# Attention value products by quads of row blocks in a fused feed-forward/attention kernel

## What was changed

The value products go by quads of row blocks. For a key block, one matmul covers all query blocks of the quad that see it: 512, 384, 256 or 128 columns in place of 256 or 128. Counted from the loops, a head has 36 value matmuls in place of 60, with the same number of columns. The first quad is made in steps 5 and 6 (two key blocks each). The second is made in steps 0 to 3 of the next head's body, two key blocks a step. Both quads use one PSUM bank. The transposed rows are laid out so that a key block's cells of a quad are side by side. The second half of the output goes from step 2 to step 4 (`y_hi`, `y_lo`, `fold_squares`). The output norm is made by halves, in steps 3 and 6, in place of once in step 3. Some router tiles share memory with others.

```diff
+        DIAG = 3 * HB + 1
+        QUAD_AT = [0, DIAG + HB * HB]
+        RECT_AT = DIAG
+        PT_CELLS = 2 * DIAG + HB * HB
+        pT_hi = sb("pT_hi", [P, PT_CELLS, P], F32R)
+        pT_lo = sb("pT_lo", [P, PT_CELLS, P], F32R)
...
-        Y_BANK = (7, 6)
-        X_BANK = (6, 7)
+        Y_BANK = 6
+        X_BANK = (7, 6)
...
+        def quad_part(pT, quad, block):
+            first = max(0, block - quad * HB)
+            at = RECT_AT + HB * block if block < quad * HB else QUAD_AT[quad] + HB * first
+            return pT[:, at:at + HB - first, :].rearrange("p a t -> p (a t)"), first * P
...
# ScalarE, body
-                    if prev and t == 2:
+                    if prev and t == (4 if att else 2):
                         y_hi(i - 1, 1)
...
-                    if prev and att and t == 3:
-                        y_rsqrt(i - 1, 0, slice(0, TB))
-                    if prev and not att and t in (2, 3):
-                        y_rsqrt(i - 1, t - 2, half_blocks(t - 2))
+                    if prev and t in ((3, 6) if att else (2, 3)):
+                        y_rsqrt(i - 1, int(t != (3 if att else 2)))
...
# VectorE, body
-                    if prev and t == 2:
+                    if prev and not att and t == 2:
                         fold_squares(i - 1, 1)
                         y_lo(i - 1, 1)
-                    if prev and att and t == 3:
-                        y_norm(i - 1, 1 - par, 0, (0, 1), False)
+                    if prev and att and t == 4:
+                        y_lo(i - 1, 1)
+                        fold_squares(i - 1, 1)
+                    if prev and att and t in (3, 6):
+                        y_norm(i - 1, 1 - par, int(t == 6), False)
...
# TensorE
+            def values(i, par, quad, blocks_):
+                if blocks_[0] == 0:
+                    if quad == 0:
                         pe.wait_ge(s_vlo, i + 1)
+                        need(pe, s_ylo, 2 * i)
+                    else:
+                        pe.wait_ge(s_ylo, 2 * i + 1)
+                last_row = HB * quad + HB - 1
+                pe.wait_ge(s_ptlo, NCH * i + FIRST[last_row] + blocks_[-1] // HB + 1)
+                for block in blocks_:
+                    hi, first = quad_part(pT_hi, quad, block)
+                    lo, first = quad_part(pT_lo, quad, block)
+                    for m, (a, b) in enumerate(((v_hi, hi), (v_hi, lo), (v_lo, hi))):
+                        last = pe.matmul(ps[:, Y_BANK, first:], a[:, par, block, :], b,
+                                         start=block == 0 and m == 0, stop=block == last_row and m == 2,
                                          skip_group_check=True)
...
+                    if prev and att and t == 6:
+                        sum_squares(i - 1, 1, False, xuse(i, QA) + 1 if nxt else xuse(i, QB) + 1)
...
-                    if prev and t < 2:
-                        values(i - 1, 1 - par, 3, t)
-                    if att and t > 1:
-                        values(i, par, (t - 2) // 2, t % 2, nxt)
+                    if prev and att and t < HB:
+                        values(i - 1, 1 - par, 1, range(2 * t, 2 * t + 2))
+                    if prev and not att and t < 2:
+                        values(i - 1, 1 - par, 1, range(4 * t, 4 * t + 4))
+                    if att and t in (HB + 1, HB + 2):
+                        values(i, par, 0, range(2 * (t - HB - 1), 2 * (t - HB)))
```

More of the change, by code:

```diff
@@ L86, in macaron_kernel @@
         stage_a = srow[:, HB * C:].bitcast(BF16)[:, 0:CC * J].rearrange("p (c j) -> p c j", c=CC)
-        PAIR_AT = [8, 0, 8, 0]
-        pT_hi = sb("pT_hi", [P, 14, 2 * P], F32R)
-        pT_lo = sb("pT_lo", [P, 14, 2 * P], F32R)
+        DIAG = 3 * HB + 1
[4 more added lines that the diff above has]
+        pT_lo = sb("pT_lo", [P, PT_CELLS, P], F32R)
+        UNUSED = pT_hi[:, QUAD_AT[0] + 10:QUAD_AT[0] + 12, :].rearrange("p a t -> p (a t)")
         qkv = sb("qkv", [P, TB, 3 * D])
@@ L123, in macaron_kernel @@
         cw_col = sb("cw_col", [P, P])
-        cw_row = sb("cw_row", [TB * E, P])
+        router_rows = qkv[:, :, :].rearrange("p b d -> p (b d)")[:, 20 * P:]
+        cw_row = router_rows[0:TB * E, 3 * P:4 * P]
         cw_dram = nc.dram_tensor("cw_dram", (2, E, T), F32, kind="Internal").ap()
@@ L141, in macaron_kernel @@
         HRING = 4
-        hT_hi, hT_lo = (t[:, 0:2 * HRING, :].rearrange("p a t -> p (a t)").rearrange("p (r t) -> p r t", t=BANK)
+        hT_hi, hT_lo = (t[:, RECT_AT:RECT_AT + HB * HB, :].rearrange("p a t -> p (a t)").rearrange("p (r t) -> p r t", t=BANK)
                         for t in (pT_hi, pT_lo))
@@ L168, in macaron_kernel @@
         gw = sb("gw", [P, CC, E])
-        gw2 = sb("gw2", [P, CC, P], F32R)
+        gw2 = UNUSED.rearrange("p (c k) -> p c k", c=CC)
         gb = sb("gb", [P, TB * E])
         lower = sb("lower", [P, E, E])
-        R = {n: sb("r_" + n, [P, TB * E]) for n in
-             ("z", "a", "u", "w", "lw", "d", "i", "rd", "v", "sp", "L", "mn", "s", "b")}
+        R = {n: (ysqT, router_rows)[k // 8][:, k % 8 * TB * E:(k % 8 + 1) * TB * E] for k, n in enumerate(
+            ("z", "a", "u", "w", "lw", "d", "i", "rd", "v", "sp", "L", "mn", "s", "b"))}
         R |= {"rank": R["d"], "cw": R["w"]}
@@ L178, in macaron_kernel, with y_sums @@
         PT_BANK, M_BANK = 2, 4
-        Y_BANK = (7, 6)
-        X_BANK = (6, 7)
+        Y_BANK = 6
+        X_BANK = (7, 6)
         A_BANKS, B_BANKS, G_BANK, ACC_BANK = (0, 1, 4), (2, 3, 5), 6, 6
         scores = ps[:, 0:2, :].rearrange("p a t -> p (a t)")
-        def y_sums(last_head, halves):
-            cells = slice(halves[0] * HB * CELLS, (halves[-1] + 1) * HB * CELLS)
-            return ps[:, halves[0] if last_head else X_BANK[0], cells]
+        def y_sums(last_head, half):
+            return ps[:, half if last_head else X_BANK[0], half * HB * CELLS:(half + 1) * HB * CELLS]
         s_x = [sem(f"s_x{i}") for i in range(2)]
@@ L246, in xuse, with row_part @@
             return 2 + 4 * i + pos
-        def pair_part(pT, t, b0, nb):
-            at = PAIR_AT[t // 2] + b0
-            return pT[:, at:at + nb, (t % 2) * P:(t % 2 + 1) * P]
+        def row_part(pT, t, b0, nb):
+            if t >= HB and b0 == 0:
+                return pT[:, RECT_AT:RECT_AT + HB * HB, :].rearrange("p (s t) d -> p s t d", t=HB)[:, :, t - HB, :]
+            at = QUAD_AT[t // HB] + t % HB
+            return pT[:, at:at + 3 * (nb - 1) + 1:3, :]
+        def quad_part(pT, quad, block):
+            first = max(0, block - quad * HB)
+            at = RECT_AT + HB * block if block < quad * HB else QUAD_AT[quad] + HB * first
+            return pT[:, at:at + HB - first, :].rearrange("p a t -> p (a t)"), first * P
         def chunk_bank(t, c, nb):
@@ L645, in pt_hi @@
                     act.wait_ge(s_pt, ch + 1)
-                    act.activation(pair_part(pT_hi, t, b0, nb), chunk_bank(t, c, nb), ACT.Copy).then_inc(s_pthi, 1)
+                    act.activation(row_part(pT_hi, t, b0, nb), chunk_bank(t, c, nb), ACT.Copy).then_inc(s_pthi, 1)
             def x_hi(use, half, dst, scale):
@@ L664, in y_hi, with y_rsqrt @@
                 need(act, s_fold, 2 * (h - 1) + half + 1)
-                act.activation(ysq[:, half_columns(half)], ps[:, Y_BANK[half], :], ACT.Square).then_inc(s_ysq, 1)
+                act.activation(ysq[:, half_columns(half)], ps[:, Y_BANK, :], ACT.Square).then_inc(s_ysq, 1)
                 need(act, s_pj, 4 * (h - 1) + 2 * half + 2)
-                act.activation(yT_hi[:, half_columns(half)], ps[:, Y_BANK[half], :], ACT.Copy, scale=y_scale[:, :])\
+                act.activation(yT_hi[:, half_columns(half)], ps[:, Y_BANK, :], ACT.Copy, scale=y_scale[:, :])\
                     .then_inc(s_yhi, 1)
-            def y_rsqrt(h, part, blocks):
-                act.wait_ge(s_yt, h + part + 1)
+            def y_rsqrt(h, half):
+                blocks = half_blocks(half)
+                act.wait_ge(s_yt, 2 * h + half + 1)
                 act.activation(y_ln[:, blocks], y_t[:, blocks], ACT.Ln).then_inc(s_yln, 1)
-                act.wait_ge(s_yln, h + part + 1)
+                act.wait_ge(s_yln, 2 * h + half + 1)
                 act.activation(y_f[:, blocks], y_ln[:, blocks], ACT.Exp, scale=-0.5).then_inc(s_yf, 1)
@@ L695, in body @@
                         dst, pos, scale = ((kT_hi, KB, k_scale), (qT_hi, QB, q_scale))[t]
-                        x_hi(xuse(i, pos), 1, half_of(dst, par, 1), scale)
+                        x_hi(xuse(i, pos), 0, half_of(dst, par, 1), scale)
                     if nxt and t in qk_steps(att):
@@ L929, in pt_lo @@
                     dve.wait_ge(s_pthi, ch + 1)
-                    dve.tensor_tensor(pair_part(pT_lo, t, b0, nb), chunk_bank(t, c, nb),
-                                      pair_part(pT_hi, t, b0, nb).bitcast(F32), ALU.subtract).then_inc(s_ptlo, 1)
+                    dve.tensor_tensor(row_part(pT_lo, t, b0, nb), chunk_bank(t, c, nb),
```

(65 more changed lines are left out.)

## What the kernel has to compute

```python
x = x + 0.5 * ffn(layernorm(x))      # 8 routed experts, 2 taken per row, and a shared one
x = x + attention(layernorm(x))      # T = 1024 rows, C = 256, H = 16 heads, D = 128
x = x + 0.5 * ffn(layernorm(x))

def attention(x):
    q, k = rmsnorm(x @ Wq, q_rms_w), rmsnorm(x @ Wk, k_rms_w)
    v = x @ Wv
    scores = einsum('bthd,bshd->bhts', q, k) / sqrt(D) + alibi_bias    # causal
    y = einsum('bhts,bshd->bhtd', softmax(scores), v)
    return rmsnorm(y, subln_w) @ Wproj
```

## The kernel as it stood

| | before |
|---|---|
| median of three runs | 712.32 us |
| profiled execution | 708.93 us, span 707.2 us |
| TensorE (PE) busy | 663.2 us, 94% |
| VectorE (DVE) busy | 518.8 us, 73% |
| ScalarE (ACT) busy | 461.0 us, 65% |
| share of PE in the chain that ended last | 80% |
| value products (L1196) in that chain | 14% |
| one head's body, in mid-kernel | 31.00 us |

### Profiler output for the unedited kernel

How to read it: one execution, slowest core, us unless ns; L and a number is a source line. 1 busy time by engine, 2 the same in 40 slices (tenths; PEclk the granted TensorE clock), 3 DMA queues, 4 the chain that set the end, 5 groups by cost and what they waited for, 6 DMA issues and landing times.

```text
span 707.2 us, 13641 instructions
## 1 busy us (share of the span) xinstructions
PE 663.2 (94%) x4468; PEld 620.4 (88%) x4468; DVE 518.8 (73%) x1218; ACT 461.0 (65%) x1024; POOL 311.1 (44%) x192
## 2 busy tenths in 40 slices
PE   3889987999999999999999999999999998589997
PEld 2678876989999999999999999999999997568886
DVE  6855663567787967878697787868778798866654
ACT  6444744677786776877677786867778676444442
POOL 3286525345353543635344354534544430204661
PEclk9999997999999999999999999999999999989999
DMA  6282000000010000000000000000000000106500
GB/s 199 80 247 85 1 1 22 2 23 8 24 31 9 24 7 22 7 30 22 7 22 7 22 20 17 22 7 22 7 0 7 8 1 1 48 0 193 137 31 30
DMA packets 18319, 25.78 MB, mean 36 GB/s; under 512 B 2704, under 2 KB 10096, under 8 KB 18288
## 3 DMA queue, kind: packets, MB, share of 16 engines
q1 hardware_dynamic: 18288, 25.38, 12.1%
HBM read 24.26 MB, written 1.11 MB: 36 GB/s over the span
## 4 chain that ended last, share of the span: by engine, by line
PE 80%; DVE 8%; ACT 5%; issue 3%; POOL 1%; DMA 1%; DVEq 0%; SPq 0%; ACTq 0%; POOLq 0%
PE ps L1164 19%; PE ps L1196 14%; PE ps L1145 13%; PE ps L1079 10%; PE ps L1174 8%; PE ps L1112 6%; PE ps L1234 5%; PE ps L1215 4%; PE ps L1058 1%; DVE bn L755 1%; DVE pT_lo L930 1%; DVE x L986 1%; ACT srow L633 1%; DVE srow L771 1%; DMA qT_hi<-cw_dram 1%
## 5 line engine op out<-in xcount | busy, mean ns | idle before, releaser
L930 DVE TENSOR_TENSOR pT_lo<-ps,pT_hi 128x512 fp32r<-128x512 f32 (+1 forms) x192 | 101.8, 551 | 67.9 <-ACT pT_hi L646 67.9
L462 POOL TENSOR_TENSOR sq<-qkv 128x1024 f32<-128x1024 f32 x32 | 60.7, 1897 | 156.9 <-ACT qkv L640 156.9
L640 ACT ACTIVATE qkv<-ps 128x384 f32<-128x384 f32 x128 | 62.4, 489 | 89.1 <-PE ps L1164 87.2
L1145 PE MATMUL ps<-kT,qT_hi 128*128 128x512 f32 (+3 forms) x384 | 109.3, 366 | 5.2 <-DVE qT_lo L935 3.2
L633 ACT ACTIVATE srow<-srow,neg_max 128x128 f32<-128x128 f32 (+7 forms) x128 | 99.1, 774 | 20.3 <-DVE neg_max L919 19.5
L919 DVE CUSTOM_DVE_ANT_0 srow<-ps,alibi 128x128 f32<-128x128 f32 (+7 forms) x128 | 96.3, 753 | 4.8 <-issue 4.8
L468 POOL TENSOR_TENSOR qkv<-qkv,qk_r 128x1024 f32<-128x1024 f32 x32 | 60.7, 1898 | 75.5 <-ACT qk_r L660 75.5
L646 ACT ACTIVATE pT_hi<-ps 128x512 fp32r<-128x512 f32 (+1 forms) x192 | 86.0, 482 | 9.7 <-PE ps L1174 9.2
L1196 PE MATMUL ps<-pT_hi,v_hi 128*128 128x256 f32 x320 | 90.0, 281 | 1.5 <-DVE pT_lo L930 1.5
L1164 PE MATMUL ps<-w_hi,xT_hi 128*128 128x384 f32 x256 | 89.5, 349 | 1.4 <-DVE xT_lo L779 1.4
L1196 PE MATMUL ps<-pT_lo,v_hi 128*128 128x256 f32 x320 | 89.9, 281 | 0.0
(11 more groups left out here) (149 smaller groups left out, 1705.3 us busy)
## 6 DMA issues: line engine op xcount, KB each, us to landing
raw<-w_qkv SPq DMA_DIRECT2D x16, 384.0 KB, 3.0
raw<-w_proj SPq DMA_DIRECT2D x16, 128.0 KB, 2.0
qT_hi<-cw_dram SPq DMA_DIRECT2D x8, 256.0 KB, 5.9
qT_lo<-cw_dram SPq DMA_DIRECT2D x8, 224.0 KB, 4.2
raw<-w_down SPq DMA_DIRECT2D x2, 768.0 KB, 6.7
x<-x_in SPq DMA_DIRECT2D x2, 512.0 KB, 4.1
qT_lo<-cw_dram SPq DMA_DIRECT2D x8, 128.0 KB, 3.9
qT_lo<-cw_dram SPq DMA_DIRECT2D x4, 256.0 KB, 3.9
```

The lines of the kernel that those rows point to most:

```text
L462: pool.tensor_tensor(sq[:, :, :], qk, qk, ALU.mult).then_inc(s_sq, 1)
L640: act.activation(qkv[:, tb, :], ps[:, M_BANK + tb % 2, 0:3 * D], ACT.Copy).then_inc(s_row, 1)
L930: dve.tensor_tensor(pair_part(pT_lo, t, b0, nb), chunk_bank(t, c, nb), pair_part(pT_hi, t, b0, nb).bitcast(F32), ALU.subtract).then_inc(s_ ...
L1145: last = pe.matmul(out_, a[:, par, q], b[:, par, k], start=n == 0, stop=n == 2)
```

## Timing with the edit

New time over old: 1.0692, so slower.

The changed kernel takes 760.38 us (median of four runs, 758.60 to 763.22), against 711.58 us for the kernel before (710.64 to 712.88). The ratio is 1.0692, with a 95% interval of 1.0661 to 1.0723. It is slower by 48.8 us. The direction was forecast, but the time lies above the forecast range.

What follows compares the result with a forecast made beforehand. TensorE was taken to bound the heads, with VectorE nearly as full in steps 4 to 7; bodies of 18.3 + 14.8 = 33.1 us against 31.00 gave +30 us, slightly discounted to 738 us, 8 times in 10 between 712 and 752.

Steps and rivals of the forecast that it cites:

- The saving by width: Value products on TensorE: 7.15 us a head falling to 6.65, 0.5 us a head and 8 us in 16 heads.
- The step named for it: Starts of 256-column matmuls 0.12 us apart, of 512-column ones 0.23, so about 0.01 us saved for each pair replaced.
- The length of steps 4 to 7: Steps 4 to 7 of a body, estimated at 14.8 us, with VectorE beginning late after the transposes.
- ScalarE's busy time, which was to rise: Steps 4 to 7: ScalarE, with 12.23 us there already, also gets the second half's two copies.
- the reason given for that length: Steps 4 to 7: moved output work gives VectorE about 14.3 us against TensorE's 12.1, so TensorE must wait.
- TensorE's need: TensorE's work in steps 4 to 7: loses 1.65 us of value products and needs 12.1 us.
- Steps 0 to 3: These steps take over about 1.1 us of value products, so TensorE needs 18.3 us there.
- The start of the sum: The length of a body before the change, taken as 31.00 us with TensorE busy throughout.
- The sum itself: A body takes 18.3 + 14.8 = 33.1 us in place of 31.00; 14 or 15 bodies give +30 us.
- The discount for VectorE's lag being made up in steps 0 to 3: Some of VectorE's lag may be made up in steps 0 to 3, so a little less than +30 us was forecast.
- The other side: Whole kernel: queues absorb the moved work, only TensorE's 8 us saving is left, 704 us; chance of faster 0.17.

## Afterwards

### Why the prediction was right on the direction and wrong on the size

The change makes the kernel slower by 48.8 us (711.58 to 760.38 us) for two reasons. It takes value products to steps 0 to 3 of a head's body, where TensorE is the limit, out of steps where the chain through VectorE and ScalarE is as long as TensorE's work was, so that those steps get no shorter. And it puts output work on VectorE inside that chain. By the runs, a body's +3.34 us (30.64 to 33.98) is made of three parts:

| part | measured by | us a body |
|---|---|---|
| place of the value products (with the new layout, and one PSUM bank each for the value sums and the k and q transposes) | value products of 256 columns, first half in steps 5 and 6, second half in steps 0 and 1, output work in step 2, against the kernel before: 33.15 against 30.64 | +2.51 |
| width of 512 in place of 256 columns | the same places with quads: 32.72 against 33.15 | -0.43 |
| second half's output work and half of the norm in steps 4 to 7, with the second quad over four steps | the change against that: 33.98 against 32.72 | +1.26 |

Point by point:

- The saving by width was right. The forecast put it at 0.5 us a head, and it measured 0.43. The step named for it, about 0.01 us for each pair replaced, makes only 0.24 us with 24 matmuls fewer.
- The length of steps 4 to 7 was right in its sum: 14.8 us was forecast and 14.95 measured. VectorE does hold these steps: the chain that ended last is on VectorE and ScalarE there, and the moved output work runs in a row in front of the low part that the transposes wait for. Cutting that half's squares' transpose and reduction to 32 of 512 columns gave back 10.5 us. The nearness of the number is partly luck, as the next point shows, and as VectorE was busy for 13.58 us where 14.3 was forecast; ScalarE's busy time, which was to rise, went from 11.87 to 11.39 us.
- The step that failed is the reason given for that length. The forecast let TensorE's need fall to 12.1 us and laid the excess on the output work moved to VectorE. With that work back in step 2, and the second quad in steps 0 and 1, steps 4 to 7 still took 14.11 us, and TensorE had 1.42 us of recorded idle time in steps 2 to 7, all of it at transposes and a score that waited for VectorE or ScalarE. These six steps lasted 21.16 us before and 21.14 us with the value products thinned out. I read this as a balance in the kernel before: TensorE was busy for all of the 21.16 us, and the loop of transposes, ScalarE copy, VectorE subtraction, minimum and exponential behind it, with the output work in VectorE's queue, was about as long. Work taken from TensorE there opens waits; work added there shows in full. Twelve more matmuls a body cost 18.2 us in the kernel before, and nothing (742.56 to 742.50 us) where the value products had left.
- Steps 0 to 3 were mis-sized: 18.3 us was forecast and 19.03 measured. Steps 1 to 3, which the value products were added to, came near the 1.1 us forecast: they are 1.26 us longer (12.60 to 13.86). But step 0 took 5.17 us in place of 4.62, with as many columns of value products as before. VectorE comes late out of step 7, and TensorE's weight loads waited in step 0 for 0.23 us for its addition of an output projection and for 0.43 us before the k transposes, which start at 325.02, and whose rows GpSimd scaled until 324.89, after a sum of VectorE's.
- The start of the sum was too high. A body is 30.64 us and not 31.00, since the cut had been 0.36 us past the next body's first transpose. So 33.1 us was +2.4 a body from the true start, where +3.34 was measured. The sum itself made +2.1. The 1.24 us missing a body are this start (0.36), steps 0 to 3 (0.73) and steps 4 to 7 (0.15).
- The discount for VectorE's lag being made up in steps 0 to 3, from +30 to +26 us, was wrong. Nothing is made up, because a body's length is the sum of a part that TensorE limits and a part that the chain limits: the chain that ended last is on TensorE up to the end of step 3 and on VectorE and ScalarE from there. Idle time of VectorE in steps 0 to 3 can't shorten the chain later, and its lag from step 7 made step 0 longer.
- The other side, that queues absorb the move and 704 us come out, didn't happen.

The Trainium skill (Perfetto Trace Analysis, Optimization Strategy) says that where the most-contended engine changes over time, interleaving the regimes can help. The traces agree: value products interleaved with the softmax steps kept TensorE busy for 21.16 of 21.16 us, and with the second half's drawn together in steps 0 and 1 of the next body it was busy for 19.72 of 21.14.

The wait view alone would have misled. It laid 16.6 us on the sum of squares that waits for its PSUM bank, but with this instruction moved behind the projection and the score the time was 758.62 us, and TensorE waited for VectorE at other instructions.

What stays open: the place's +2.51 us a body holds the new layout and the single PSUM banks too, which no run parted from it. Steps 2 to 7 stayed at 21.1 to 21.3 us in three kernels with different amounts of TensorE work, and no wait that TensorE had there is for one of these banks, so no sign of a cost of these two shows there, but that is no test of them. That the chain was about as long in the kernel before is taken from these three kernels; no run of the kernel before had less work for TensorE.

### What to carry to other kernels

When an engine is 100% busy in a stretch, ask how long the chain of the other engines through the same stretch is before moving work out of it: if that is about as long, the work that leaves saves nothing there and costs in full where it arrives. Adding a known amount of work to the busy engine, before and after, shows in one run each whether it has hidden room. And test the largest entry of a wait view by moving it alone, since the wait may only move to the next instruction.

### What the runs showed of the hardware that was not expected

After the last head's scores, the stretch from its step 7 to the second group of the last feed-forward part's transposes was longer, with fewer matmuls. The first row is of the kernel before, the second of the one after:

```profile
601.00:621.22 20.22, 11.58 (x83) 10.56 (x83) 16.70 (x51) 9.03 (x25) 4.00 (x3) 0.93 0.15 42
```

```profile
651.92:675.57 23.65, 14.59 (x74) 12.34 (x74) 17.56 (x56) 9.33 (x27) 4.00 (x3) 0.76 0.13 36
```

It took 3.4 us more with nine matmuls fewer, and TensorE's mean granted clock was 0.76 in place of 0.93, so more of the stretch passed at the lower of its two levels, 1.2 GHz. TensorE has long waits there in both kernels (busy 11.58 of 20.22 us, and 14.59 of 23.65). How much of the 3.4 us is the clock and how much the second quad's larger part there, no run parts for this kernel. In two others the stretch went with the clock. With the output work back in step 2, it took (up to the first group of these transposes) 20.90 us at 0.78; with the output projections of steps 4 and 7 made twice as well, 19.31 us at 0.86, with six matmuls more:

```profile
632.61:653.51 20.90, 12.42 (x67) 10.59 (x67) 15.13 (x46) 7.77 (x21) 4.00 (x3) 0.78 0.14 40
632.61:651.92 19.31, 11.24 (x73) 9.87 (x73) 15.13 (x46) 7.77 (x21) 4.00 (x3) 0.86 0.16 44
```
